# Cross-attention scores: one 128-row matmul for two heads in place of two 51-row matmuls side by side

## The chip, the cores and the metric

The kernel runs on one core of a Trainium2 chip. The metric is the device time of one execution in microseconds (us), lower is better. Names used below: PE is TensorE (PEld its weight loads), DVE is VectorE, ACT is ScalarE, POOL is GpSimd, SP is SyncE, whose queue issues the DMAs. SBUF is the on-chip memory of 128 partitions, PSUM the eight banks (512 fp32 wide) that PE writes.

## The reference, cut to what matters

The model is four transformer-like layers over 32 sequences of 100 tokens of width 128. Layers 0, 1 and 3 each hold self-attention over the 100 tokens, then cross-attention to a context of 1444 tokens per sequence, then an MLP. Layer 2 is a router with experts. The change touches the cross-attention of layers 0, 1 and 3 alone. In layer 0, for one sequence, this is

```python
q_c = _ln(x) @ W_qc + b_qc                       # 100 x 128
kv_c = _ln(context) @ W_kvc + b_kvc              # 1444 x 256
k_c, v_c = jnp.split(kv_c, 2, axis=-1)           # 16 heads of 8 each
c_attn_w = jax.nn.softmax(jnp.einsum('bhqd,bhsd->bhqs', q_c, k_c) * scale, axis=-1)
c_attn_out = jnp.einsum('bhqs,bhsd->bhqd', c_attn_w, v_c)
```

Layer 1 leaves out the normalization of the context, layer 3 does the same as layer 1 with its own weights.

## The kernel before, in words

**The stacks.** A head has only 8 dimensions, and fp32 accuracy is wanted from bf16 matmuls. So each query and key is split into three bf16 parts, and six products of parts are stacked along the contraction: 6 x 8 = 48 rows (`CROWS`). Three more rows carry the negative row maximum of the softmax, split in the same way, against ones in the keys: 51 rows (`CROWS_NEG`). The 16 heads are held as 8 pairs. The first head of a pair (`e = 0`) lies in partitions 0 to 63, the second (`e = 1`) in partitions 64 to 127 (`HALF = 64`). `kst` holds the keys [128, 8 pairs, 1444], `qst` the queries [128, 8 pairs, 100]. There are three of each, used in turn (`LAG = 3`).

**The loop.** `cross_attention_phase` runs over slots, one per sequence (32 per layer), and a slot runs over 12 tiles of 128 keys, called steps here (`kt`). In a step PE does, in this fixed order (`pe_slot`):

- the scores of the step, in two calls of `pe_scores` (4 pairs each, L1159): per pair two matmuls of 51 rows, with 128 keys as weights and 100 queries streaming, one in the upper and one in the lower half of the partitions; 16 matmuls in a step;
- two maxima tiles of the next sequence (`pe_max`, L1136): 48 rows, 100 queries as weights, 482 or 480 keys streaming, into a ring of three PSUM banks, which DVE reduces (L1295);
- the values of the step before (`pe_values`, L1176): 16 fp32 matmuls with 9 output rows each, which the trace records as 32;
- two more maxima tiles;
- in some steps preparation of later sequences in the same ring of banks: values (V0, V1, V2, L1119), transposed context (T0 to T2, L1105) and keys (K0 to K2, L1113), read by ACT. In layers 0 and 1 preparation stands behind steps 1 to 5 of a slot, in layer 3 behind steps 0, 1, 3, 4, 6 and 7 (`PREPS`). Step 8 has the transpose of the maxima (L1146).

**What orders it.** The order on each engine is written out by hand, and semaphores tie the engines: scores wait until ACT has taken the exponential two calls earlier (`exp_done`), since the scores alternate between two pairs of banks; a maxima or preparation tile waits until the tile three before it in the ring has been read (`pe_ring_free`); ACT's exponential (L1250) takes 800 columns from two banks. SP loads `kst` by one DMA and `qst` by 12 DMAs per slot (L1413), and the negative maxima by 6 (L1422).

Of the kernel before, what the change touches and what calls it, by code (L numbers as in the profile page):

```python
# [10 lines left out]
P = 128  # L11
B = 32
N = 100
# [971 lines left out]
def cross_attention_phase(g, wk, kb, wv, context):  # L985
# [16 lines left out]
    CUTS = [(0, S)] if normed else [(0, BANK), (BANK, 2 * BANK), (2 * BANK, S)]  # L1002
    ST_BANK, O_BANK, RING = 0, 4 * BANK, 5 * BANK
    TURN_KT = 8
    K_RUNS = ((0, 3), (3, 2), (5, 1))
    KW = 16 * 2 * len(K_RUNS)
    Q_SLOTS = ((0, 3), (3, 2), (5, 1))
# [12 lines left out]
    with ExitStack() as st:  # L1020
# [30 lines left out]
        st_full, exp_done, pv_done = sem("scores_full"), sem("exp_done"), sem("pv_done")  # L1051
        o_read, o_moved = sem("o_read"), slots("o_moved")
        ones, zeros, ctx_std, stacks_set = sem("ones"), sem("zeros"), sem("ctx_std"), sem("stacks_set")
        ones_written, ctx_kept = sem("ones_written"), sem("ctx_kept")
        set_up = 1 + 2 * LAG


# [65 lines left out]
        def pe_max(slot, x):  # L1123

            k, t = max_tile(slot, x)
            if k is None:
                return
            s, r = k.s, k.r
            if t == 0:
                wait(g.pe, k_loaded[s], 16 * (r + 1))  # L1130
                wait(g.pe, qst_loaded[s], 16 * 12 * (r + 1))
            pe_ring_free(slot, x)
            at = bank_of(x)
            e, c, j = t % 2, (t // 2) % 3, t // 6
            a, w, row0 = starts[c], widths[c], HALF * e
            nc.tensor.matmul(ps[0:N, at:at + w], g.qst[s][row0:row0 + CROWS, j, :], g.kst[s][row0:row0 + CROWS, j, a:a + w],  # L1136
                             start=True, stop=True).then_inc(m_full, 1)

        def pe_turn_max(slot):
# [8 lines left out]
        def pe_scores(k, n):  # L1148

            b, s, r = k.b, k.s, k.r  # L1150
            kt, hf = n // 2, n % 2
            if n == 0:
                wait(g.pe, neg_loaded[s], 16 * 6 * (r + 1))
            wait(g.pe, exp_done, H2 * b + n - 1)
            for jj in range(4):
                for e in range(2):
                    o = ST_BANK + (2 * hf + e) * BANK + N * jj
                    rows = slice(HALF * e, HALF * e + CROWS_NEG)
                    ins = nc.tensor.matmul(ps[0:kts[kt], o:o + N], g.kst[s][rows, 4 * hf + jj, 128 * kt:128 * kt + kts[kt]],  # L1159
                                           g.qst[s][rows, 4 * hf + jj, :], start=True, stop=True)  # L1160
            ins.then_inc(st_full, 1)

        def pe_values(k, kt):


            b, s, r = k.b, k.s, k.r
            if kt == 0:
                wait(g.pe, o_read, b)
                wait(g.pe, p_read, S1 * b + PREP_INDEX["V2"] + 1)
            wait(g.pe, exp_done, H2 * b + 2 * kt + 2)  # L1170
            for hf in range(2):
                for e in range(2):
                    for jj in range(4):
                        h, q = 8 * e + 4 * hf + jj, 32 * jj
                        o = O_BANK + N * (2 * e + hf)
                        ins = nc.tensor.matmul(ps[q:q + VW, o:o + N], vals[s][:, kt, h, :],  # L1176
                                               probs[kt % 2][hf][:, N * (4 * e + jj):N * (4 * e + jj) + N],
                                               start=(kt == 0 and hf == 0 and e == 0), stop=(kt == KT - 1),
                                               skip_group_check=True)
            ins.then_inc(pv_done, 1)  # L1180
# [219 lines left out]
        def sp_stacks(k):  # L1400
# [7 lines left out]
            for e in range(2):  # L1408
                for part, (first, copies) in enumerate(Q_SLOTS):
                    src = g.qx[b // per, e, part].rearrange("(d j) n -> d j n", j=PAIRS)[:, :, N * (b % per):N * (b % per) + N]  # L1410
                    for slot in range(first, first + copies):
                        at = HALF * e + HD * slot
                        sp.dma_start(g.qst[s][at:at + HD, :, :], src).then_inc(qst_loaded[s], 16)  # L1413

        def sp_negmax(k):
            b, s, r = k.b, k.s, k.r
            sp = g.sp
            wait(sp, neg_steps, 4 * b + 4)
            for e in range(2):
                for part in range(3):  # L1420
                    at = HALF * e + CROWS + part
                    sp.dma_start(g.qst[s][at:at + 1, :, :], nparts[8 * e:8 * e + 8, part, :]).then_inc(neg_loaded[s], 16)  # L1422

        def sp_keep_ctx(k):
            b, s, sp = k.b, k.s, g.sp
# [44 lines left out]
        with nc.Block() as block:  # L1470
# [56 lines left out]
            @block.gpsimd  # L1527
            def _(pool):
                g.pool = pool
                if normed:  # L1530
                    pool_norm(first)
                for b in range(-3, 1):
# [8 lines left out]
            def _(sp):  # L1541
# [3 lines left out]
                if normed:  # L1545
                    sp.wait_ge(stacks_set, 1)
                    for s in range(LAG):
                        for e in range(2):
                            rows = slice(HALF * e + CROWS, HALF * e + HALF)
                            sp.dma_start(g.kscr[s][rows, :], g.kst[0][rows, :, :].rearrange("p j n -> p (j n)")).then_inc(ones_written, 16)  # L1550
                    sp.wait_ge(ones_written, 16 * 2 * LAG)
                for b in range(-3, 1):
                    sp_slot(known(b))
                for i in range(loops):
# [407 lines left out]
def stack_scope(g, stack):  # L1962
# [1 line left out]
    nc = g.nc  # L1964
    g.serial += 1
    g.kst = [stack.enter_context(nc.sbuf_tensor(f"kst{s}_{g.serial}", [P, PAIRS, S], BF16)) for s in range(LAG)]
    g.qst = [stack.enter_context(nc.sbuf_tensor(f"qst{s}_{g.serial}", [P, PAIRS, N], BF16)) for s in range(LAG)]


def transformer_layer(g, a, pre, names, eps, l1):  # L1970
# [166 lines left out]
```

## Time and profile before

| | |
|---|---|
| Median of 3 runs | 5610.3 us (5598.22 to 5611.39) |
| Profiled execution, its own time | 5610.3 us |
| Its span (first to last instruction of the program) | 5608.5 us |
| PE / PEld / DVE / ACT / POOL busy | 84% / 52% / 69% / 52% / 26% |
| Mean granted clock of PE in the profiled execution | 0.881 of 2.4 GHz |

The share of busy time is over the whole span. The cross-attention loops run from about 440 to 1700, 2170 to 3370 and 4370 to 5510 us in the span and make up most of it. Between them lie self-attention, projections, the MLPs and layer 2, which the change leaves alone. A PE matmul's record is longer than the time until the next one may start, since matmuls are pipelined: spacing is read from start to start.

### The profile page before, as it was taken

The page shows a single profiled execution, that of the slowest core. Times are in us where ns is not written, and L with a number is a line of the kernel's source. Part 1 is how long each engine was busy: PE and PEld are TensorE (multiplying, and loading weights), DVE is VectorE, ACT ScalarE, POOL GpSimd, SP SyncE. Part 2 cuts the span into 40 slices and gives each one's busy share as a digit, 9 for nine tenths or more (in the row PEclk, how much of TensorE's full clock was granted, in tenths as well). Part 3 has the DMA queues.
Part 4 walks back from the last instruction along what each step waited for, and adds up shares of the span by engine and source line. Part 5 has one row for each costly group of instructions (what it writes and reads, how often), then busy time and mean ns, then how long its engine had stood idle before and what let it go on. Part 6 is the DMA issues. An engine that isn't in the chain of part 4 may idle for free. (4 is left out here: it accounts for less than half of the span.)

```text
span 5608.5 us, 168125 instructions
## 1 busy us (share of the span) xinstructions
PE 4687.2 (84%) x72434; PEld 2927.4 (52%) x72434; DVE 3878.7 (69%) x7814; ACT 2923.3 (52%) x4527; POOL 1466.7 (26%) x1189
## 2 busy tenths in 40 slices
PE   4858888889887676999999987888586799999987
PEld 2624555555553453555555553564363355555554
DVE  5547888888874554888888863555554688888883
ACT  2324666666664332666666663215323366666664
POOL 1024444444410103333333310000201333333320
PEclk6668999999998566999999998999766799999998
DMA  3425555555520436666666630540241555666640
GB/s 82 67 65 170 183 156 166 179 159 168 176 89 12 86 50 185 192 188 195 198 199 202 196 99 16 185 154 1 62 72 46 177 184 184 193 189 197 195 130 17
DMA packets 481664, 766.00 MB, mean 137 GB/s; under 512 B 144922, under 2 KB 381882, under 8 KB 468538
## 3 DMA queue, kind: packets, MB, share of 16 engines
q1 hardware_dynamic: 462394, 741.14, 44.5%
q10 hardware_dynamic: 18528, 14.11, 1.1%
q8 instruction: 571, 9.36, 0.7%
q14 instruction: 171, 1.40, 0.1%
HBM read 465.48 MB, written 287.75 MB: 134 GB/s over the span
## 5 line engine op out<-in xcount | busy, mean ns | idle before, releaser
L1295 DVE TENSOR_REDUCE maxima<-ps 100x1 f32<-100x482 f32 (+1 forms) x4608 | 2719.4, 649 | 654.0 <-PE ps L1136 643.2
L1250 ACT ACTIVATE probs<-ps 128x800 f32<-128x800 f32 (+1 forms) x2304 | 1784.9, 834 | 538.8 <-PE ps L1159 536.5
L1136 PE MATMUL ps<-kst,qst 48*100 48x482 bf16 (+1 forms) x4608 | 1256.4, 407 | 147.3 <-DVE maxima L1295 77.0
L1347 POOL TENSOR_TENSOR kparts<-kf,zero 128x512 bf16<-128x512 f32 (+2 forms) x448 | 545.1, 1217 | 1950.9 <-ACT kf L1222 1911.4
L1176 PE MATMUL ps<-probs,vals 128*9 128x100 f32 x36864 | 1039.0, 254 | 6.0 <-ACT probs L1250 1.1
L1176 PEld LDWEIGHTS ps<-probs,vals 128*9 128x9 f32 x36864 | 751.4, 92 | 262.3 <-issue 173.2
L1159 PE MATMUL ps<-qst,kst 51*128 51x100 bf16 x18432 | 698.1, 209 | 48.9 <-ACT probs L1250 24.0
L1136 PEld LDWEIGHTS ps<-kst,qst 48*100 48x100 bf16 x4608 | 402.8, 123 | 607.4 <-DVE maxima L1295 391.6
L1159 PEld LDWEIGHTS ps<-qst,kst 51*128 51x128 bf16 x18432 | 526.9, 97 | 331.3 <-issue 189.1
L1228 ACT ACTIVATE vals<-ps 128x512 f32<-128x512 f32 (+1 forms) x288 | 161.9, 562 | 488.7 <-PE ps L1119 488.7
L1113 PE MATMUL ps<-ctxT,perm_wk_L 128*128 128x512 f32 (+1 forms) x576 | 304.3, 631 | 58.6 <-DVE maxima L1295 32.6
L763 ACT ACTIVATE probs<-ps 100x800 f32<-100x800 f32 x192 | 159.7, 837 | 367.8 <-PE ps L711 363.1
L1222 ACT ACTIVATE kf<-ps,perm_b_L 128x512 f32<-128x512 f32 (+1 forms) x288 | 190.4, 661 | 282.3 <-PE ps L1113 272.8
L1378 POOL TENSOR_TENSOR kparts<-kf,kparts 128x512 bf16<-128x512 f32 (+2 forms) x224 | 304.8, 1361 | 17.6
L1374 POOL TENSOR_TENSOR kf<-kf,kparts 128x512 f32<-128x512 f32 (+2 forms) x224 | 304.7, 1360 | 17.6
L775 DVE TENSOR_REDUCE maxima<-ps 100x4 f32<-100x400 f32 x384 | 205.6, 570 | 139.6 <-PE ps L689 138.4
L1119 PE MATMUL ps<-wkv_L,ctxT 128*128 128x128 f32 (+1 forms) x1536 | 234.1, 298 | 31.9 <-DVE maxima L1295 28.8
L689 PE MATMUL ps<-kst 96*100 96x100 bf16 x1152 | 142.9, 287 | 130.9 <-DMA kst<-k_parts 102.7
L1119 PEld LDWEIGHTS ps<-wkv_L,ctxT 128*128 128x128 f32 (+1 forms) x1536 | 190.2, 195 | 86.7 <-DVE maxima L1295 71.9
L689 PEld LDWEIGHTS ps<-kst 96*100 96x100 bf16 x1152 | 118.3, 191 | 156.2 <-issue 104.5
L1105 PE MATMUL ps<-ident,ctok 128*128 128x128 f32 (+1 forms) x768 | 130.6, 291 | 79.1 <-POOL ctok L1360 42.0
L1113 PEld LDWEIGHTS ps<-ctxT,perm_wk_L 128*128 128x128 f32 x576 | 95.0, 195 | 160.2 <-DVE maxima L1295 109.9
(260 smaller groups left out, 4521.3 us busy)
## 6 DMA issues: line engine op xcount, KB each, us to landing
kst<-ctx_k_stack SPq DMA_DIRECT2D x96, 2888.0 KB
ctx_k_stack<-kparts SPq DMA_DIRECT2D x192, 541.5 KB
ctx_k_stack<-kparts SPq DMA_DIRECT2D x192, 361.0 KB
ctok<-in_ctx_dram SPq DMA_DIRECT2D x64, 704.0 KB
ctx_k_stack<-kparts SPq DMA_DIRECT2D x192, 180.5 KB
ctx_turned<-ctxT SPq DMA_DIRECT2D x32, 722.0 KB
cT<-ctx_turned SPq DMA_DIRECT2D x32, 722.0 KB, 5.6
ctxT<-ctx_turned SPq DMA_DIRECT2D x32, 722.0 KB
```

The lines of the kernel that those rows point to most:

```text
L689: ins = nc.tensor.matmul(ps[0:N, o:o + N], queries[s][0:SROWS, h // 2, q0:q0 + N], keys[0:SROWS, h // 2, k0:k0 + N], start=True, stop=True)
L775: nc.vector.tensor_reduce(maxima[:, t // 4, c:c + 4], ps[0:N, at:at + CH].rearrange("p (h k) -> p h k", h=4), AX.X, ALU.max).then_inc(m_re ...
L1113: ins = nc.tensor.matmul(ps[:, at:at + w], wk, turned[s][:, a:a + w], start=True, stop=True)
L1119: ins = nc.tensor.matmul(ps[0:n, at + 128 * q:at + 128 * q + 128], turned[s][:, 128 * kt:128 * kt + n], wv, start=True, stop=True)
L1136: nc.tensor.matmul(ps[0:N, at:at + w], g.qst[s][row0:row0 + CROWS, j, :], g.kst[s][row0:row0 + CROWS, j, a:a + w], start=True, stop=True). ...
L1159: ins = nc.tensor.matmul(ps[0:kts[kt], o:o + N], g.kst[s][rows, 4 * hf + jj, 128 * kt:128 * kt + kts[kt]], g.qst[s][rows, 4 * hf + jj, :], ...
L1176: ins = nc.tensor.matmul(ps[q:q + VW, o:o + N], vals[s][:, kt, h, :], probs[kt % 2][hf][:, N * (4 * e + jj):N * (4 * e + jj) + N], start=( ...
L1250: nc.scalar.activation(probs[kt % 2][hf][0:kts[kt], :].rearrange("p (k n) -> p k n", k=2), src, ACT.Exp).then_inc(exp_done, 1)
L1295: nc.vector.reduce_max(maxima[:, col:col + 1], ps[0:N, at:at + widths[c]], AX.X).then_inc(m_read, 1)
L1347: return nc.gpsimd.tensor_tensor(out, src, g.zero[0:src.shape[0], 0:1].to_broadcast(list(src.shape)), ALU.add)
L1374: nc.gpsimd.tensor_tensor(kf[:, a:z], kf[:, a:z], parts[:, 0, a:z], ALU.subtract).then_inc(split, 1)
L1378: nc.gpsimd.tensor_tensor(parts[:, 2, a:z], kf[:, a:z], parts[:, 1, a:z], ALU.subtract).then_inc(parts_ready, 1)
```

## The change

`qst` becomes [128, 8 pairs, 200]. The queries of the first head of a pair stand in columns 0 to 99 of partitions 0 to 63, those of the second in columns 100 to 199 of partitions 64 to 127; the rest is zero. The zeros are written once at the start of each cross-attention phase, by POOL, ahead of its other work, and SP waits for that before its first slot. `pe_scores` then does one matmul per pair over all 128 partitions with 200 columns streaming: the zeros drop the other head's keys. Both heads' scores land beside each other in one bank instead of in two, so `pe_values` reads the probabilities at `N * (2 * jj + e)`. Maxima tiles slice their own 100 columns as weights; otherwise they are as before.

```diff
             e, c, j = t % 2, (t // 2) % 3, t // 6
             a, w, row0 = starts[c], widths[c], HALF * e
-            nc.tensor.matmul(ps[0:N, at:at + w], g.qst[s][row0:row0 + CROWS, j, :], g.kst[s][row0:row0 + CROWS, j, a:a + w],
+            nc.tensor.matmul(ps[0:N, at:at + w], g.qst[s][row0:row0 + CROWS, j, N * e:N * e + N], g.kst[s][row0:row0 + CROWS, j, a:a + w],
                              start=True, stop=True).then_inc(m_full, 1)
...
             for jj in range(4):
-                for e in range(2):
-                    o = ST_BANK + (2 * hf + e) * BANK + N * jj
-                    rows = slice(HALF * e, HALF * e + CROWS_NEG)
-                    ins = nc.tensor.matmul(ps[0:kts[kt], o:o + N], g.kst[s][rows, 4 * hf + jj, 128 * kt:128 * kt + kts[kt]],
-                                           g.qst[s][rows, 4 * hf + jj, :], start=True, stop=True)
+                o = ST_BANK + (2 * hf + jj // 2) * BANK + 2 * N * (jj % 2)
+                ins = nc.tensor.matmul(ps[0:kts[kt], o:o + 2 * N], g.kst[s][0:KROWS, 4 * hf + jj, 128 * kt:128 * kt + kts[kt]],
+                                       g.qst[s][0:KROWS, 4 * hf + jj, :], start=True, stop=True)
             ins.then_inc(st_full, 1)
...
-                                               probs[kt % 2][hf][:, N * (4 * e + jj):N * (4 * e + jj) + N],
+                                               probs[kt % 2][hf][:, N * (2 * jj + e):N * (2 * jj + e) + N],
...
-                        at = HALF * e + HD * slot
-                        sp.dma_start(g.qst[s][at:at + HD, :, :], src).then_inc(qst_loaded[s], 16)
+                        at = QHALF * e + HD * slot
+                        sp.dma_start(g.qst[s][at:at + HD, :, N * e:N * e + N], src).then_inc(qst_loaded[s], 16)
...
-                    at = HALF * e + CROWS + part
-                    sp.dma_start(g.qst[s][at:at + 1, :, :], nparts[8 * e:8 * e + 8, part, :]).then_inc(neg_loaded[s], 16)
+                    at = QHALF * e + CROWS + part
+                    sp.dma_start(g.qst[s][at:at + 1, :, N * e:N * e + N], nparts[8 * e:8 * e + 8, part, :]).then_inc(neg_loaded[s], 16)
...
             def _(pool):
                 g.pool = pool
+                for s in range(LAG):
+                    nc.gpsimd.memset(g.qst[s][:, :, :], 0.0).then_inc(queries_zeroed, 1)
                 if normed:
                     pool_norm(first)
...
                     sp.wait_ge(ones_written, 16 * 2 * LAG)
+                sp.wait_ge(queries_zeroed, LAG)
                 for b in range(-3, 1):
                     sp_slot(known(b))
...
-    g.qst = [stack.enter_context(nc.sbuf_tensor(f"qst{s}_{g.serial}", [P, PAIRS, N], BF16)) for s in range(LAG)]
+    g.qst = [stack.enter_context(nc.sbuf_tensor(f"qst{s}_{g.serial}", [P, PAIRS, 2 * N], BF16)) for s in range(LAG)]
```

`QHALF` and `KROWS` are new names for 64 and 128. The order of PE's work in layer 0, from the key preparation behind step 4 to that behind step 5, before (L1113 key preparation, L1159 scores, L1136 maxima tiles, L1176 values; `x16` is a count, `128x100` the output's rows and columns):

```order
L1113 MATMUL ps<-ctxT,perm_wk_L 128x512
L1159 MATMUL ps<-qst_11,kst_11 128x100 x16
L1136 MATMUL ps<-kst_11,qst_11 100x482 x2
L1176 MATMUL ps<-probs_101,vals_101 9x100 x16
L1136 MATMUL ps<-kst_11,qst_11 100x482 x2
L1113 MATMUL ps<-ctxT,perm_wk_L 128x512
```

The same place with the change (line numbers shift by one or two):

```order
L1114 MATMUL ps<-ctxT,perm_wk_L 128x512
L1158 MATMUL ps<-qst_11,kst_11 128x200 x8
L1137 MATMUL ps<-kst_11,qst_11 100x482 x2
L1175 MATMUL ps<-probs_101,vals_101 9x100 x16
L1137 MATMUL ps<-kst_11,qst_11 100x482 x2
L1114 MATMUL ps<-ctxT,perm_wk_L 128x512
```

Nothing moves: 16 matmuls of 100 columns become 8 of 200 in the same place.

The steps that follow, on PE, have no preparation behind them. Before:

```order
L1159 MATMUL ps<-qst_11,kst_11 128x100 x16
L1136 MATMUL ps<-kst_11,qst_11 100x480 x2
L1176 MATMUL ps<-probs_101,vals_101 9x100 x16
L1136 MATMUL ps<-kst_11,qst_11 100x482 x2
L1159 MATMUL ps<-qst_11,kst_11 128x100 x16
L1136 MATMUL ps<-kst_11,qst_11 100x482 x2
L1176 MATMUL ps<-probs_101,vals_101 9x100 x16
```

With the change:

```order
L1158 MATMUL ps<-qst_11,kst_11 128x200 x8
L1137 MATMUL ps<-kst_11,qst_11 100x480 x2
L1175 MATMUL ps<-probs_101,vals_101 9x100 x16
L1137 MATMUL ps<-kst_11,qst_11 100x482 x2
L1158 MATMUL ps<-qst_11,kst_11 128x200 x8
L1137 MATMUL ps<-kst_11,qst_11 100x482 x2
L1175 MATMUL ps<-probs_101,vals_101 9x100 x16
```

Here too the order is the same; what is new is that a matmul over all 128 partitions now stands between matmuls over half of them.

## Rows read from the trace of the kernel before

**Rows 1.** The page, part 1: busy time and share of each engine, instructions.
```profile
PE 4687.2 (84%) x72434; PEld 2927.4 (52%) x72434; DVE 3878.7 (69%) x7814; ACT 2923.3 (52%) x4527; POOL 1466.7 (26%) x1189
```

**Rows 2.** Windows view, cross-attention of layers 0, 1, 3 (columns in first line).
```profile
core 0: us, PE busy (x) PEld busy (x) DVE busy (x) ACT busy (x) POOL busy (x), PEclk, DMA share, GB/s
475.60:1660.50 1184.90, 1059.95 (x20428) 659.87 (x20431) 1005.62 (x2415) 798.15 (x1118) 494.94 (x235) 0.96 0.52 161
2208.10:3332.50 1124.40, 1042.23 (x20440) 653.01 (x20439) 914.90 (x1674) 719.70 (x1032) 364.14 (x352) 0.97 0.60 189
4406.10:5469.40 1063.30, 976.65 (x20094) 610.84 (x20093) 918.27 (x1673) 666.60 (x947) 367.74 (x355) 0.98 0.58 180
```

**Rows 3.** Line L1301 (once per slot) in layers 0, 1, 3: first and last start.
```profile
L1301 DVE TENSOR_REDUCE rowmax<-maxima x32: 202/203/205, 475.6 to 1660.5; 100x16 f32<-100x48 f32 x32
...
L1301 DVE TENSOR_REDUCE rowmax<-maxima x32: 202/203/205, 2208.1 to 3332.5; 100x16 f32<-100x48 f32 x32
...
L1301 DVE TENSOR_REDUCE rowmax<-maxima x32: 202/203/204, 4406.1 to 5469.4; 100x16 f32<-100x48 f32 x32
```

**Rows 4.** Waits view, layers 0, 1, 3: us in total, times, longest.
```profile
DVE maxima L1295 <- PE ps L1136: 172.9, 206, 2.2
...
DVE maxima L1295 <- PE ps L1136: 204.4, 176, 3.0
...
DVE maxima L1295 <- PE ps L1136: 138.8, 205, 3.9
```

**Rows 5.** Timeline of step 5 with its preparation: start, length, engine, line, shapes, count.
```profile
735.10 0.53 PE L1159 MATMUL ps<-qst,kst 51*128 51x100 bf16 x16
735.48 0.37 PE L1136 MATMUL ps<-kst,qst 48*100 48x482 bf16 x2
735.77 0.88 PE L1176 MATMUL ps<-probs,vals 128*9 128x100 f32 x32
735.88 2.37 DVE L1295 TENSOR_REDUCE maxima<-ps 100x1 f32<-100x482 f32 x4 [0.76 <-PE ps L1136]
736.58 0.42 PE L1136 MATMUL ps<-kst,qst 48*100 48x482 bf16 x2
737.16 1.83 PE L1113 MATMUL ps<-ctxT,perm_wk_L 128*128 128x512 f32 x4 [0.16 <-DVE maxima L1295]
```

**Rows 6.** Timeline of the two steps behind it, without preparation.
```profile
738.92 0.53 PE L1159 MATMUL ps<-qst,kst 51*128 51x100 bf16 x16
739.70 4.65 DVE L1295 TENSOR_REDUCE maxima<-ps 100x1 f32<-100x480 f32 x8 [1.45 <-PE ps L1136]
740.63 0.86 PE L1159 MATMUL ps<-qst,kst 51*128 51x100 bf16 x16
741.14 0.20 PEld L1159 LDWEIGHTS ps<-qst,kst 51*128 51x128 bf16 x8 [0.30 <-ACT probs L1250]
742.93 0.53 PE L1159 MATMUL ps<-qst,kst 51*128 51x100 bf16 x16
```

**Rows 7.** Line L1159: ns min/median/max, first and last start, forms.
```profile
L1159 PE MATMUL ps<-qst,kst x18432: 201/204/289, 486.2 to 5496.2; 51*128 51x100 bf16 x182, 51*36 51x100 bf16 x17
```

**Rows 8.** Timeline of self-attention scores (200 columns), PE at full and at half clock.
```profile
287.27 0.55 PE L711 MATMUL ps<-kst 102*100 102x200 bf16 x4
...
132.41 0.90 PE L711 MATMUL ps<-kst 102*100 102x200 bf16 x4 [6.20 <-DMA kst<-nparts]
```

**Rows 9.** Line L711: ns min/median/max.
```profile
L711 PE MATMUL ps<-kst x576: 247/371/408, 132.4 to 4251.1; 102*100 102x200 bf16 x192
```

**Rows 10.** Groups by line with shapes: count | busy us, mean ns | idle before, releasers.
```profile
L1159 PEld LDWEIGHTS ps<-qst,kst 51*128 51x128 bf16 x16896 | 489.8, 98 | 309.7 <-issue 170.5 <-ACT probs L1250 60.6 <-DMA qst<-nparts 22.9
L361 POOL MEMSET kst<- 128x6400 bf16 x3 | 16.3, 5431 | 236.9 <-POOLq L264 236.9
L1358 POOL TENSOR_TENSOR ctok<-ctok,meanvar 128x1408 f32<-128x1408 f32 x32 | 81.5, 2547 | 137.4 <-DVE rstd L1282 137.4
```

More of the change, by code:

```diff
@@ L1004, in cross_attention_phase @@
     TURN_KT = 8
+    QHALF, KROWS = HALF, P
     K_RUNS = ((0, 3), (3, 2), (5, 1))
@@ L1053, in cross_attention_phase @@
         ones, zeros, ctx_std, stacks_set = sem("ones"), sem("zeros"), sem("ctx_std"), sem("stacks_set")
-        ones_written, ctx_kept = sem("ones_written"), sem("ctx_kept")
+        ones_written, queries_zeroed, ctx_kept = sem("ones_written"), sem("queries_zeroed"), sem("ctx_kept")
         set_up = 1 + 2 * LAG
```

## The prediction

> **What bounds the kernel now.** I read the totals first: PE is the busiest engine, DVE next [rows 1]. Shares over the whole span do not say who sets the pace, so I read the three cross-attention stretches by windows [rows 2]. They are 1184.9, 1124.4 and 1063.3 us, together 60% of the span. In each, PE is busy 89 to 93% and DVE 81 to 86% at 96 to 98% of the full clock, so the two share the bound. A slot takes 1184.9/31 = 38.2 us in layer 0, 36.3 in layer 1, 34.3 in layer 3 [rows 3].
>
> The waits say how they share it: DVE waits for a maxima tile 172.9, 204.4 and 138.8 us in the three layers [rows 4], 4 to 6 us of each slot. The timeline shows where. In a step with preparation behind it [rows 5] PE is the chain: scores from 735.10, maxima tiles from 735.48, values from 735.77, maxima tiles from 736.58, preparation from 737.16, and the next scores at 738.92. DVE has nothing queued, sits idle 0.76 us before its first tile and 1.45 us before the next step's [rows 5, 6]. The preparation itself waits for tiles that DVE has read, so whatever delays the first maxima tile delays the whole step: scores stand on the path there in full. In steps without preparation DVE runs eight reductions in 4.65 us without a gap [rows 6], 2.3 us a step. PE, when nothing holds it, passes such a step in 1.71 us (738.92 to 740.63); the next takes 2.30 us (740.63 to 742.93), DVE's pace. There scores are covered.
>
> **The matmuls themselves.** Sixteen score matmuls of 100 columns take 0.53 us from first start to last end; one is 0.204 long [rows 7]. That leaves 0.33 us for 15 spacings, 22 ns each, 44 ns for a pair of heads. But 100 columns at 2.4 GHz are 42 ns. So the two halves of the array take their columns at the same time, and a pair costs what one matmul costs. This is what the change gives up: it replaces two streams of 100 beside each other by one of 200.
>
> What 200 columns cost, the self-attention shows [rows 8, 9]: four matmuls in 0.55 us, one 0.247 long, leave 0.30 for three spacings, 101 ns on average; the columns alone are 200/2.4 = 83. Those four start after a matmul of another array shape, with their first weight load exposed. I take 86 ns, the columns and the same 2 to 3 ns that the pairs show, and count the entry by itself. At half clock the four take 0.90, with 371 for one, 176 ns a spacing against 167 for the columns. For one step of scores, four calls' worth of pairs in two calls of four: 8 x 45 = 0.36 us before, 8 x 86 = 0.69 after.
>
> The Trainium skill says the same from the other side (TensorE: Matmul & The Clock Gate, Part 3, Packing small matmuls): a matmul with few contraction rows takes as long as a full one, and the gain lies in running several in distinct row groups at once. The trace agrees with 44 ns per pair. By that rule the zeros buy nothing and the packing is undone; if rows rather than columns cost time, the 0.33 would not arise.
>
> **Entering and leaving the full array.** From scores to maxima tiles (both on half the rows) before: 0.38 us from 735.10 to 735.48, which is 0.36 of columns and 0.02. From two maxima tiles side by side (482/2.4 = 0.20) to values (another shape): 0.29, so 0.09. From values to maxima tiles: 0.81 from 735.77 to 736.58, where 32 records at (0.88 - 0.25)/31 = 20 ns make 0.65, so up to 0.16 [rows 5]. I take 0.09 for a change of shape and 0.02 for none, 0.07 more each; bounds 0 and 0.14. The change adds one between scores and maxima tiles in every step. Entering the scores, it adds one after maxima tiles, but removes one after preparation, which uses the full array already. So a step's scores cost more by:
> - after preparation: 0.33 + 0.07 - 0.07 = 0.33 us;
> - elsewhere: 0.33 + 0.07 + 0.07 = 0.47 us.
>
> The Trainium skill has the rule (TensorEngine Tiling, Key Properties) that a change of tiling mode, not of tile, drains the engine. The trace's 0.09 against 0.02 agrees. Without such a cost both lines would be 0.33, and the sum below 13 us smaller.
>
> **The sum.** Scores with preparation ahead of them: 5 per slot in layers 0 and 1, 6 in layer 3, in 32 slots each: 16 x 32 = 512, times 0.33 = 169 us, all on the path by rows 5. Elsewhere: 7, 7 and 6 per slot, 0.47 each. Their cover is DVE's 2.3 us a step against PE's 1.71, which becomes 2.18. That nearly fills it. A step in which PE is already held (by ACT, 0.30 us at 741.14 in [rows 6], or by DVE's other work) will let it through. Ends: 0 of 20, or 20 of 20, that is 0 to 301 us. The nearest row is DVE's unbroken 4.65 us, near the lower end; but PE needs its fast step to refill the ring after a run of preparation. I take one per slot: 96 x 0.47 = 45 us.
>
> Edits at nothing: the same 12 and 6 query DMAs per slot; their source already came in runs of 100, only the destination now steps. The probabilities that values read stand in another order, same size. ACT still takes 800 columns from two banks; its data is ready 0.17 us later per call (4 x 0.041), which ACT's own queue of exponentials covers (except in steps already counted). The maxima tiles' weights keep their 100 columns. Weight loads halve in number; they were hidden before and remain so, at 98 ns for 128 columns [rows 10], overlapped at 22 ns spacing. Three memsets on POOL of 1600 elements: 5.431 us for 6400 make 1.36 each, 4.1 per layer, 12 in all. In layer 0 the POOL norm queued behind them waits for DVE's statistics anyway (137.4 us in all, [rows 10]); SP holds its queue for them, with the two first context loads already out. I take 0, upper end 12.
>
> Sum: 169 + 45 = 214 us on the profiled execution's 5610.3, which is also the median of the runs: 5824 us. By layer, slots of 40.3, 38.4 and 36.7 us.
>
> **Rivals.**
> - *Hidden.* DVE is the bound in truth, and PE's longer scores fill PE's idle time. For: 4.65 us without a gap, 81 to 86% busy. Against: 0.76 and 1.45 us of DVE idle right behind score bursts. Time 5610 to 5622.
> - *Faster: PE is bound by its instruction count.* The changed kernel has 9216 fewer score matmuls and weight loads. The profile puts 170.5 us of PEld's idle time ahead of these loads to issue [rows 10], and 22 ns a record is short. If issue were the limit and each record cost 22 ns whatever its columns, 8 records would save 0.18 us a step: over 512 steps on the path 92 us, 5518. It decides if a 200-column matmul follows the last in under 45 ns. Against: rows 8 show 101, and half clock nearly doubles it, as columns do and issue does not.
> - *Dearer switches or exposed loads.* If every one of the eight costs 101 ns and a switch 0.16: after preparation 0.81 + 0.16 - 0.38 - 0.14 = 0.45; elsewhere 0.73. Then PE's step of 1.71 becomes 2.44, over DVE's 2.3, and all 20 others show 0.14, and one per slot the whole 0.73: 230 + 90 + 70 = 390 us, 6000.
> - *Half.* The clock: the mean over the stretches is 0.96 to 0.98 [rows 2], so 4 to 8% of the time runs at 1.2 GHz. A fuller PE may lose that less often; if all of it went, PE would gain 2 to 4% of 3373 us, some 100, of which the part on the path is less. Together with no exposed step elsewhere: 169 - 100 = 69 at the least, 5680.
>
> **How the numbers follow.** Forecast (5745 to 5910): 0.80. Hidden 0.04, faster 0.03, half 0.06, dearer 0.07. What this kernel's measurement can tell from no change is 0.3%, 17 us. Faster 0.03, same 0.04, slower 0.93. The range runs from 169 less some clock gained (135) to 300, past which only the dearer case lies: 5745 to 5910.
>
> **What would show it.** Right: L1158 (200 columns, 9216 matmuls) at 86 ns from start to start; 0.78 us from first scores to first maxima tile where it was 0.38; DVE's wait for maxima tiles up from 516 to about 730 us; slots of 40.3, 38.4, 36.7 us; steps without preparation at 2.2 to 2.3 us, so that the 1.71 us step is gone. Wrong: matmuls under 50 ns apart, or DVE's waits unchanged with slots as before (hidden), or steps without preparation above 2.4 us (dearer), or a granted clock of 1.00 with slots under 39.5 us in layer 0 (half).

## The result, and the profile after

The changed kernel takes 5787.2 us (median of 4 runs, 5784.2 to 5790.0) against 5604.3 us for the kernel before (4 runs, 5598.0 to 5611.4). The ratio is 1.0323, with a 95% interval of 1.0308 to 1.0337: 3.2% slower, 181 us on 5604 by the ratio and 183 by the medians. The forecast was 5824 us, a loss of 214 us.

Part 1 of the changed kernel's profile page answers to [rows 1], and its row of the score matmuls to [rows 7]:

```profile
PE 4939.3 (85%) x63218; PEld 3160.8 (55%) x63218; DVE 3879.1 (67%) x7814; ACT 2941.4 (51%) x4527; POOL 1483.5 (26%) x1198
...
L1158 PE MATMUL ps<-qst,kst 128*128 128x200 bf16 (+1 forms) x9216 | 999.1, 250 | 10.3 <-DMA qst<-nparts 4.1
```

PE issues 9216 matmuls fewer and is busy 252 us longer. DVE does the same work in the same time. The timeline of a step with key preparation behind it and of the two steps that follow (layer 0), which answers to [rows 5, 6]:

```profile
1041.07 0.85 PE L1158 MATMUL ps<-qst,kst 128*128 128x200 bf16 x8
1041.85 0.41 PE L1137 MATMUL ps<-kst,qst 48*100 48x482 bf16 x2
1042.19 0.88 PE L1175 MATMUL ps<-probs,vals 128*9 128x100 f32 x32
1043.00 0.41 PE L1137 MATMUL ps<-kst,qst 48*100 48x482 bf16 x2
1043.57 1.83 PE L1114 MATMUL ps<-ctxT,perm_wk_L 128*128 128x512 f32 x4 [0.16 <-DVE maxima L1294]
1045.24 0.85 PE L1158 MATMUL ps<-qst,kst 128*128 128x200 bf16 x8
1046.46 4.66 DVE L1294 TENSOR_REDUCE maxima<-ps 100x1 f32<-100x480 f32 x8 [1.80 <-PE ps L1137]
1047.51 0.86 PE L1158 MATMUL ps<-qst,kst 128*128 128x200 bf16 x8
1049.79 0.86 PE L1158 MATMUL ps<-qst,kst 128*128 128x200 bf16 x8
```

Eight matmuls last 0.85 us with 0.25 for the last one: seven spacings of 86 ns. From the scores to the maxima tiles it takes 0.78 us (1041.07 to 1041.85), where it took 0.38. DVE's idle time ahead of the next step's first tile is 1.80 us where it was 1.45. The fast step of 1.71 us is gone: the two steps without preparation take 2.27 and 2.28 us, and DVE still runs its eight reductions without a gap, as before (4.66 us).

The three cross-attention stretches, by windows (us, PE, PEld, DVE, ACT, POOL busy, PEclk, DMA share, GB/s), answer to [rows 2, 3]:

```profile
483.40:1723.60 1240.20, 1143.72 (x17484) 733.63 (x17487) 1005.05 (x2416) 804.12 (x1118) 496.70 (x235) 0.99 0.50 154
2266.60:3451.60 1185.00, 1122.39 (x17482) 732.05 (x17485) 916.57 (x1673) 723.07 (x1032) 365.75 (x353) 0.99 0.57 179
4525.70:5646.60 1120.90, 1059.07 (x17138) 689.54 (x17141) 917.67 (x1673) 672.00 (x947) 368.96 (x355) 0.99 0.54 170
```

They grew by 55.3, 60.6 and 57.6 us, 173.5 of the profiles' 176.3. DVE's wait for a maxima tile (waits view of each stretch), which answers to [rows 4], grew from 516 to 705 us:

```profile
DVE maxima L1294 <- PE ps L1137: 232.7, 192, 3.0
...
DVE maxima L1294 <- PE ps L1137: 265.1, 193, 2.5
...
DVE maxima L1294 <- PE ps L1137: 206.9, 223, 2.9
```

**Slots at full clock.** The mean slot hides that the granted clock of PE was not the same in both kernels. Here are two slots in a row in the kernel before, twice in layer 0, then in layers 1 and 3 (first and last start of the line that runs once a slot), and the granted clock of the two stretches of layer 0 in the windows view:

```profile
L1301 DVE TENSOR_REDUCE rowmax<-maxima x3: 202/203/204, 629.7 to 705.3; 100x16 f32<-100x48 f32 x3
L1301 DVE TENSOR_REDUCE rowmax<-maxima x3: 203/204/204, 705.3 to 783.2; 100x16 f32<-100x48 f32 x3
L1301 DVE TENSOR_REDUCE rowmax<-maxima x3: 202/203/204, 2463.8 to 2535.5; 100x16 f32<-100x48 f32 x3
L1301 DVE TENSOR_REDUCE rowmax<-maxima x3: 203/203/203, 4825.1 to 4892.0; 100x16 f32<-100x48 f32 x3
```

```profile
629.70:705.30 75.60, 67.40 (x1346) 41.93 (x1337) 65.30 (x160) 52.73 (x75) 33.62 (x17) 1.00 0.56 170
705.30:783.20 77.90, 70.03 (x1346) 43.72 (x1339) 65.53 (x161) 52.84 (x75) 33.69 (x17) 0.96 0.54 166
```

The same work takes 75.6 us at a granted clock of 1.00 and 77.9 us at 0.96. The changed kernel, in layers 0, 1 and 3:

```profile
L1300 DVE TENSOR_REDUCE rowmax<-maxima x3: 203/203/204, 688.0 to 768.7; 100x16 f32<-100x48 f32 x3
L1300 DVE TENSOR_REDUCE rowmax<-maxima x3: 203/203/203, 2384.7 to 2461.6; 100x16 f32<-100x48 f32 x3
L1300 DVE TENSOR_REDUCE rowmax<-maxima x3: 203/203/204, 4890.9 to 4963.3; 100x16 f32<-100x48 f32 x3
```

| us per slot | layer 0 | layer 1 | layer 3 |
|---|---|---|---|
| before, mean over 31 | 38.2 | 36.3 | 34.3 |
| before, at full clock | 37.8 | 35.85 | 33.45 |
| changed, mean over 31 | 40.0 | 38.2 | 36.2 |
| changed, at full clock | 40.35 | 38.45 | 36.2 |
| forecast | 40.3 | 38.4 | 36.7 |

The forecast was added to the mean slots before, so the mean slots of the changed kernel are its counterpart; it lies above all three of them, and that it meets the slots at full clock in layers 0 and 1 is chance.

The loss at full clock is 2.55, 2.6 and 2.75 us a slot, 245 us over 3 x 31 slots. Of that, 71 us did not arrive, since the stretches grew by 173.5 only. Before, the stretches are 52 us longer than 31 slots at full clock (1184.9 - 31 x 37.8 = 13, then 13 and 26); after, they are 19 us shorter. Where these 71 us lie can be read slot by slot, from the starts of the same line and the granted clock of each slot in the windows view. All three layers together, us above or below slots at full clock:

| | before | changed |
|---|---|---|
| first slot | 6 | 9 |
| the next 27, granted clock below 1.00 | 42 (24 of 81 slots) | 0 (no slot) |
| the next 27, granted clock 1.00 | 8 | -1 |
| last three | -4 | -27 |
| sum | 52 | -19 |

In the last three slots preparation runs out, since no later sequence needs it: in layer 0 before, the last matmul of key preparation starts at 1582.6 us, and the last of the 31 (a slot is counted here from step 8 to step 8) has none at all. Its windows, first before (layer 0), then changed (layer 0), then layer 3 of a kernel with half-array scores that kept the full clock there (the one with the short transpose first, below):

```profile
1623.90:1660.50 36.60, 31.73 (x643) 19.98 (x635) 29.77 (x54) 18.59 (x25) 0.00 (x0) 0.79 0.04 10
1690.80:1723.60 32.80, 29.50 (x555) 19.08 (x551) 29.61 (x56) 18.84 (x26) 0.00 (x0) 1.00 0.04 11
5438.60:5471.10 32.50, 27.70 (x657) 17.06 (x657) 29.71 (x55) 18.79 (x25) 0.00 (x0) 1.00 0.05 13
```

At full clock this last one takes 32.5 us with half-array scores and 32.8 to 32.9 with full-array ones. So of the 23 us between -4 and -27 about half is a loss that never stood there, and half is the clock; 11 and 12 us is an estimate from the last three slots that kept the full clock. All this is read from one execution of each kernel. With the storage alone (first experiment), whose slots at full clock are those of the kernel before, the sum of the column is about 40 instead of 52.

### The profile page after: what moved, and what is told of

It is laid out like the page before. It is cut to its first block and busy times, and to the rows that moved or that the text cites. A ratio compares the mean times of both kernels' runs of the same rounds, so it can differ in the third digit from the quotient of the medians.

```text
span 5784.8 us, 149703 instructions
## 1 busy us (share of the span) xinstructions
PE 4939.3 (85%) x63218; PEld 3160.8 (55%) x63218; DVE 3879.1 (67%) x7814; ACT 2941.4 (51%) x4527; POOL 1483.5 (26%) x1198
## 5 line engine op out<-in xcount | busy, mean ns | idle before, releaser
L1137 PE MATMUL ps<-kst,qst 48*100 48x482 bf16 (+1 forms) x4608 | 1101.4, 412 | 101.2 <-DMA qst<-cross_q_parts 49.3
L1175 PE MATMUL ps<-probs,vals 128*9 128x100 f32 x36864 | 1012.1, 250 | 5.5 <-ACT probs L1249 0.8
L1158 PE MATMUL ps<-qst,kst 128*128 128x200 bf16 (+1 forms) x9216 | 999.1, 250 | 10.3 <-DMA qst<-nparts 4.1
L1158 PEld LDWEIGHTS ps<-qst,kst 128*128 128x128 bf16 (+1 forms) x9216 | 761.4, 98 | 264.1 <-issue 152.8
L1175 PEld LDWEIGHTS ps<-probs,vals 128*9 128x9 f32 x36864 | 734.1, 90 | 255.1 <-issue 225.7
L1137 PEld LDWEIGHTS ps<-kst,qst 48*100 48x100 bf16 x4608 | 335.3, 119 | 616.6 <-DVE maxima L1294 325.9
L1114 PE MATMUL ps<-ctxT,perm_wk_L 128*128 128x512 f32 (+1 forms) x576 | 305.6, 633 | 61.4 <-DVE maxima L1294 32.9
L1120 PE MATMUL ps<-wkv_L,ctxT 128*128 128x128 f32 (+1 forms) x1536 | 227.8, 293 | 36.6 <-DVE maxima L1294 33.2
```

The costliest lines, as they stand in the source:

```text
L1114: ins = nc.tensor.matmul(ps[:, at:at + w], wk, turned[s][:, a:a + w], start=True, stop=True)
L1120: ins = nc.tensor.matmul(ps[0:n, at + 128 * q:at + 128 * q + 128], turned[s][:, 128 * kt:128 * kt + n], wv, start=True, stop=True)
L1158: ins = nc.tensor.matmul(ps[0:kts[kt], o:o + 2 * N], g.kst[s][0:KROWS, 4 * hf + jj, 128 * kt:128 * kt + kts[kt]], g.qst[s][0:KROWS, 4 * hf ...
```

## The experiments

One theory stood at first, with three rivals. *Columns*: two half-array matmuls stream 100 columns each at the same time, one full-array matmul streams 200, and the difference stands on PE's path wherever preparation precedes. The rivals are the storage, the matmul count, and the changes of array shape. Ratios are to the kernel before on the same chip. To compare kernels beyond their ratios, the slots at full clock serve, read as above; the rows of layer 1 in four of them stand together behind the sixth experiment.

**Storage alone.** Wide stacks, zeros, waits and DMA destinations as changed, scores and probabilities as before:

```diff
-                o = ST_BANK + (2 * hf + jj // 2) * BANK + 2 * N * (jj % 2)
-                ins = nc.tensor.matmul(ps[0:kts[kt], o:o + 2 * N], g.kst[s][0:KROWS, ...], g.qst[s][0:KROWS, 4 * hf + jj, :], ...)
+                for e in range(2):
+                    o = ST_BANK + (2 * hf + e) * BANK + N * jj
+                    rows = slice(HALF * e, HALF * e + CROWS_NEG)
+                    ins = nc.tensor.matmul(ps[0:kts[kt], o:o + N], g.kst[s][rows, ...], g.qst[s][rows, 4 * hf + jj, N * e:N * e + N], ...)
```

The values read the probabilities in the old order again, too.

> The changed kernel with its wide query stacks, zeros, memsets, wait and stepped DMA destinations, but the scores again as 16 half-array matmuls of 100 columns in the old banks. Theory (columns on PE's path): as the kernel before, ratio 0.999 to 1.002, 78 us or less of the 183 remain and most likely under 5; DVE's first slots at most 4 us later for the memsets. Rival (storage: stepped destinations, memsets, wider tiles cost the time): at least half of the loss stays, 5690 us or more.

Measured: ratio 0.9988 (0.9968 to 1.0009). Slots at full clock 37.75, 35.85, 33.35 us. The storage costs nothing that can be told from noise; the loss lies in the matmuls. Counting these edits at nothing is borne out.

**Full array, 100 columns each.** The same columns in twice as many matmuls:

```diff
-                ins = nc.tensor.matmul(ps[0:kts[kt], o:o + 2 * N], ..., g.qst[s][0:KROWS, 4 * hf + jj, :], ...)
+                for e in range(2):
+                    o = ST_BANK + (2 * hf + jj // 2) * BANK + 2 * N * (jj % 2) + N * e
+                    ins = nc.tensor.matmul(ps[0:kts[kt], o:o + N], ..., g.qst[s][0:KROWS, 4 * hf + jj, N * e:N * e + N], ...)
```

> The changed kernel, but each 200-column matmul as two full-array matmuls of 100 columns each (16 again instead of 8, same storage, same PSUM places). Theory (columns decide): 16 x 44 ns is 0.70 us as 8 x 86 is 0.69, so the same time as the changed kernel within 15 us, about 5790, slots of 40.5, 38.5, 36.3 us. Rival (each full-array matmul and its weight load has a fixed price of 80 ns or more, whatever its columns): 16 x 86 = 1.4 us of scores a step, steps without preparation at 2.9 us, 6100 us or more.

Measured: 5816.8 us, ratio 1.0379 (1.0359 to 1.0400); slots 40.55, 38.7, 36.55. That is 0.2, 0.25 and 0.35 us a slot over the changed kernel, about 25 us in all (31 by the two ratios), where at most 15 were expected. Timeline of this kernel:

```profile
1041.49 0.88 PE L1159 MATMUL ps<-qst,kst 128*128 128x100 bf16 x16
```

Sixteen matmuls of 100 columns last 0.88 us, so (0.88 - 0.20)/15 = 45 ns each, and eight of 200 last 0.85. Count costs little; columns decide. This also bears on the rival of the prediction in which fewer instructions make the kernel faster: at equal columns, halving their number saves 0.2 to 0.35 us of a slot of 36 to 41.

**Every pair twice.** The kernel before with doubled columns and no new change of array shape (an edit of the kernel before):

```diff
-                for e in range(2):
+                for e in (0, 1, 0, 1):
```

> The kernel before, with every score matmul issued twice in a row over the same result (32 half-array matmuls a step, 16 pairs), storage and banks as before. It doubles the columns that a step streams and adds no change of array shape. Theory: 16 x 45 = 0.72 us of scores, all of it on the path after preparation; slots of about 40.0, 38.0, 35.7 us and the granted clock at 1.00 in the loops as in the changed kernel; 5760 to 5780 us. Rival (changes of array shape make the loss, columns are hidden behind DVE): under 5640 us.

Measured: 5806.0 us, ratio 1.0360 (1.0339 to 1.0381), above the expected 5780. Slots at full clock are 39.95, 38.05 and 35.85, as forecast: 2.15, 2.2 and 2.4 us for the columns alone. What was wrong is that the other slots would look like these. The stretches take 1246.4, 1189.9 and 1126.8 us, more than those of the changed kernel, whose slots at full clock are longer. In layers 0 and 1 the granted clock did not stay at 1.00 (8 and 4 of the 27 slots between the first and the last three are below it, 24 us in all). In layer 3 it did, and yet many slots take 36.3 to 37.1 us instead of 35.85; the cause of that stays open.

**Full array, half the columns.** Changes of array shape as changed, columns as before; the second head of every pair is left out, and ACT reads what stands there. The start of the phase now zeroes all of PSUM ahead of the bank of the outputs as well, so that ACT finds zeros. The kernel leaves out half of the scores, and its output is not that of the reference:

```diff
-                ins = nc.tensor.matmul(ps[0:kts[kt], o:o + 2 * N], ..., g.qst[s][0:KROWS, 4 * hf + jj, :], ...)
+                ins = nc.tensor.matmul(ps[0:kts[kt], o:o + N], ..., g.qst[s][0:KROWS, 4 * hf + jj, 0:N], ...)
```

> The changed kernel, but each matmul streams the 100 columns of the first head of its pair alone: 8 full-array matmuls of 100 columns a step. The scores of every second head are left out; ACT reads what stands in those columns. Columns as before the change (0.36 us a step), changes of array shape as in the changed kernel. Theory: shape changes alone are worth 0 to 25 us, so 5600 to 5630 us. Rival (shape changes make the loss): 5700 us or more.

Measured: 5629.1 us, ratio 1.0047 (1.0028 to 1.0065). Slots 38.35, 36.35 and 33.85: 0.55, 0.5 and 0.4 us for the changes of shape alone. With the columns alone that makes 2.7, 2.7 and 2.8, where the changed kernel lost 2.55, 2.6 and 2.75. To within 0.15 us a slot the loss is the sum of the two, and columns are four fifths of it. The timeline of layer 0 shows a place where the changes of shape get through, the first step without preparation:

```profile
1059.36 0.52 PE L1158 MATMUL ps<-qst,kst 128*128 128x100 bf16 x8
1061.29 0.74 PE L1158 MATMUL ps<-qst,kst 128*128 128x100 bf16 x8
```

It takes 1.93 us, where it took 1.71 before and takes 2.27 in the changed kernel.

**Full array only where no preparation precedes.** From here on the form of the scores is chosen per step (`behind_preps` holds the steps that preparation precedes):

```diff
+        whole = lambda k, kt: kt not in behind_preps
...
+                if whole(k, kt):
+                    (one 128-row matmul of 200 columns)
+                    continue
+                (two half-array matmuls)
```

> The scores as one 128-row matmul of 200 columns only in the steps that no preparation precedes (7 a slot in layers 0 and 1, 6 in layer 3); in the steps behind preparation as two half-array matmuls, as before. Storage as in the changed kernel. Theory: these steps carry a part of the loss, 0.4 to 0.9 us a slot at full clock, slots of 38.5, 36.6, 33.9 us without a clock drop, and in exchange the granted clock stays at 1.00 for longer: 5600 to 5650 us. Rival (PE is the bound in all steps): half of the change's loss, 5690 us or more. Rival (all hidden): not above the kernel before.

Measured: 5618.8 us, ratio 1.0050 (1.0035 to 1.0066); slots 38.4, 36.45, 34.15, so 0.6, 0.6 and 0.7 us. The granted clock is 0.99 in all three stretches, where it was 0.96 to 0.98. The window of layer 0:

```profile
474.80:1660.90 1186.10, 1086.21 (x18723) 679.82 (x18726) 1006.44 (x2415) 802.31 (x1118) 496.08 (x235) 0.99 0.52 161
```

**Full array only behind preparation.** `whole = lambda k, kt: kt in behind_preps`.

> The complement: one 128-row matmul of 200 columns only in the steps behind preparation (5, 5 and 6 a slot), two half-array matmuls elsewhere. Theory: most of the loss at full clock, about 2.0, 2.0 and 2.4 us a slot, slots of 39.8, 37.9, 35.8 us, clock drops as in the kernel before or fewer: 5750 to 5800 us. Rival (only steps without preparation matter, where PE and DVE are level): under 5680 us.

Measured: 5763.7 us, ratio 1.0310 (1.0271 to 1.0348); slots 39.75, 37.85, 35.65, so 1.95, 2.0 and 2.2 us. The two parts add up to the changed kernel's loss, 2.55, 2.6 and 2.9 against 2.55, 2.6 and 2.75. The clock does not come back in layer 0, though PE is busier there than before; in layers 1 and 3 it is 0.99. The window of layer 0:

```profile
479.30:1731.90 1252.60, 1130.25 (x19200) 719.41 (x19199) 1006.40 (x2415) 801.25 (x1118) 495.18 (x235) 0.96 0.49 152
```

Layer 1 at full clock in four of these kernels (first and last start, over two slots, of the line that runs once a slot). Every pair twice:

```profile
L1301 DVE TENSOR_REDUCE rowmax<-maxima x3: 203/203/204, 3158.6 to 3234.7; 100x16 f32<-100x48 f32 x3
```

Full array, half the columns:

```profile
L1300 DVE TENSOR_REDUCE rowmax<-maxima x3: 203/204/204, 2697.8 to 2770.5; 100x16 f32<-100x48 f32 x3
```

Full array where no preparation precedes:

```profile
L1311 DVE TENSOR_REDUCE rowmax<-maxima x3: 203/203/203, 2898.6 to 2971.5; 100x16 f32<-100x48 f32 x3
```

Full array behind preparation:

```profile
L1311 DVE TENSOR_REDUCE rowmax<-maxima x3: 203/203/203, 2582.9 to 2658.6; 100x16 f32<-100x48 f32 x3
```

Half of each difference is a slot: 38.05, 36.35, 36.45, 37.85 us, against 35.85 before and 38.45 changed.

**The short transpose first.** In the changed kernel the step behind T1 and T2 lost more than its neighbours. Timeline of the changed kernel, PE, at that place:

```profile
1036.18 1.49 PE L1106 MATMUL ps<-ident,ctok 128*128 128x128 f32 x8 [0.36 <-DVE maxima L1294]
1037.60 0.86 PE L1158 MATMUL ps<-qst,kst 128*128 128x200 bf16 x8
```

And of the kernel before:

```profile
730.67 1.49 PE L1105 MATMUL ps<-ident,ctok 128*128 128x128 f32 x8 [0.36 <-DVE maxima L1295]
731.92 0.56 PE L1159 MATMUL ps<-qst,kst 51*128 51x100 bf16 x15
```

From the first transpose to the scores it is 1.42 us after and 1.25 before. The last transpose of this group has 36 rows only. The test, in the kernel before:

```diff
-                for q, kt in enumerate(range(4 * i, 4 * i + 4)):
+                for q, kt in sorted(enumerate(range(4 * i, 4 * i + 4)), key=lambda x: kts[x[1]]):
```

> The kernel before, with the transposes of the last, short group of context (T2: 128, 128, 128 and 36 keys) issued with the short one first. In the changed kernel the step behind T1, T2 lost 0.6 us against 0.3 in its neighbours. Theory: before the change the half-array scores could start while the 36-row transpose, itself only on the upper rows, still ran (S at its start); a full-array transpose last makes them wait: step 3 of a slot grows from 3.49 to about 3.65 us in layer 0 and from 3.11 to 3.27 in layer 1, layer 3 (no transposes) stays. Rival (the 0.6 comes from elsewhere): step 3 unchanged.

Timeline of this kernel, PE, same place:

```profile
735.14 1.49 PE L1105 MATMUL ps<-ident,ctok 128*128 128x128 f32 x8 [0.35 <-DVE maxima L1295]
736.57 0.54 PE L1159 MATMUL ps<-qst,kst 51*128 51x100 bf16 x16
```

Now it is 1.43 us with half-array scores too. With the 36-row transpose last, half-array scores start 0.17 us sooner; full-array scores lose that. It is 0.17 us a slot in layers 0 and 1, 11 us in all. The slots of this kernel are 37.9, 36.05 and 33.45: 0.1 and 0.2 us longer in layers 0 and 1, and none in layer 3, which has no such transposes in its loop. The kernel was run once (5609.4 us), so its total says nothing; the reading rests on these durations. In the changed kernel this step lost 0.6 us and its neighbours 0.3 to 0.4; the 0.17 is over half of that difference.

**Can the clock be had without the columns?** Where no preparation precedes, full-array scores cost 0.6 to 0.7 us a slot and came with a higher clock. Three kernels looked for a cheaper subset of steps. First only the last two slots of each layer: `whole = lambda k, kt: k.b >= B - 2`.

> One 128-row matmul of 200 columns only in the last two of the 32 slots of each layer, two half-array matmuls in the 30 others. In the kernel before the last slot takes about 35 us with PE at half clock for part of it, in the changed kernel 30.8 at full clock. Theory (the changed kernel gets clock back there): the last slot becomes 31 us, total 8 to 14 us below the kernel before, 5593 to 5599. Rival (the shorter last slot has another cause than the form of the scores): same as before within 5 us.

Measured: ratio 1.0021 (0.9989 to 1.0054), the same as before. The theory's 8 to 14 us did not come. In its profile the last slot but one does take 29.7 and 29.8 us in layers 0 and 1, as in the changed kernel, where it took 34.0 and 33.2 before (from the last exponential of the slot ahead to its own). But the clock falls in the slot ahead instead, in layer 0 for 17 us from 1614.8. From the last start but two of the line that runs once a slot to the last exponential of the last slot but one, layer 0 takes 77.3 us before, 77.0 here and 72.9 in the changed kernel. So the form of these scores moved the drop and did not remove it, as far as one execution tells. Then steps 7 to 10: `whole = lambda k, kt: kt in (9, 10) or (kt in (7, 8) and kt not in behind_preps) or k.b == B - 1`.

> One 128-row matmul of 200 columns in steps 9 and 10 of every slot, in steps 7 and 8 of layers 0 and 1, and in the whole last slot of each layer; half-array pairs elsewhere. From the steps of the changed kernel against before: step 9 +0.42, step 10 -0.32, steps 7 and 8 about -0.1, so about nothing a slot at full clock (37.8 to 37.9, 35.9 to 36.0, 33.4 to 33.6 us). Theory (the clock comes back where the full-array scores stand): most clock drops in the loops gone, 10 to 35 us below the kernel before, ratio 0.994 to 0.998. Rival (clock drops stay unless nearly every step is changed, or the rhythm of the slot alone sets them): ratio 0.999 to 1.003.

Measured: 5603.5 us, ratio 1.0002 (0.9986 to 1.0018), no gain, as the rival had it. Windows of its three stretches:

```profile
479.40:1664.50 1185.10, 1068.95 (x19460) 668.31 (x19463) 1006.88 (x2416) 800.01 (x1118) 495.70 (x235) 0.98 0.52 161
2206.10:3319.10 1113.00, 1044.27 (x19460) 662.92 (x19463) 915.31 (x1673) 721.45 (x1032) 366.66 (x354) 0.99 0.60 191
4396.90:5466.00 1069.10, 983.47 (x19614) 619.78 (x19613) 919.38 (x1673) 666.55 (x947) 367.70 (x355) 0.97 0.57 179
```

Against [rows 2], layer 1 is 11.4 us shorter and its clock 0.99 instead of 0.97. Layer 0 is level: its slots are 38.1 at full clock, 0.3 longer. Layer 3 is 5.8 longer at 0.97. The same with steps 9 to 11: `whole = lambda k, kt: kt in (9, 10, 11) or k.b == B - 1`.

> The same with steps 9, 10 and 11 of every slot and the last slot. Step 11 costs 0.25 us more in all layers, so slots of about 38.1, 36.2, 33.7 us, 22 us in all; it stands right before the second place of the clock drops, 8 to 9 us behind the transpose of the maxima. Theory: these drops go, the first kind (right behind that transpose) stays: 5590 to 5615 us, ratio 0.998 to 1.002. Rival: no drop goes, ratio 1.004.

Measured: 5634.5 us, ratio 1.0055 (1.0034 to 1.0076), above the expected 5615 and the rival's 1.004. No kind of clock drop went, and in layer 0 they cost more: 44 us between the first and the last three slots, where it was 15. Its window:

```profile
484.10:1703.10 1219.00, 1105.75 (x19720) 692.12 (x19719) 1008.62 (x2416) 798.12 (x1118) 494.90 (x235) 0.94 0.51 157
```

None of the kernels beats the one before.

## Why the prediction was right, and where its terms were off

- **The stream.** 86 ns from start to start and 0.78 us from scores to maxima tiles came as chosen: the self-attention rows [rows 8, 9] gave 101 at most and the columns 83 at least, and the choice between them was right.
- **Scores behind preparation: 169 us forecast, 197 measured** (1.95, 2.0, 2.2 us a slot, times 32), by the kernel that changes these alone. The last slots of a layer have less or no preparation, so both figures are too high for the whole layer. Part of the rest is the short transpose, 11 us: I had counted leaving the preparation as a change of shape saved, always, and at this place half-array scores had started 0.17 us sooner than full-array ones.
- **Scores elsewhere: 45 forecast, 61 measured** (0.6, 0.6, 0.7). That about one score burst of the slot gets through, and not all seven, was a choice between 0 and 301 us; the runs put it at 1.3. That it came so near is in part luck.
- **Changes of shape: priced with 13 us, measured 46** (0.55, 0.5, 0.4 a slot). This cuts the same loss another way and does not come on top of the 258 below. Before, 0.24 us passed from the second pair of maxima tiles to the scores (740.39 to 740.63 in the kernel before), after, 0.35 (1047.16 to 1047.51): 0.11 for one change, where 0.07 was taken, inside the bounds of 0 and 0.14. Wrong was also how many of them count: the fast step takes 1.93 instead of 1.71 us with them alone, and 0.5 us a slot is four or five of them, not two.
- **The clock: the step that failed.** The sum was made of durations at full clock, but set on a profile in which the clock was not full, and what the change gives back there was left at zero, as a rival of 0.06. By the table of slots it was 42 us in the slots between the first and the last three, and some 12 in the last three, 54 us of the 71. The rest of the 71 is not the clock: about 11 us are a loss counted in last slots that have little or no preparation (the prediction too counts 5 or 6 scores behind preparation in all 32 slots), and 9 us are slots that took longer at a full clock before; the first slots, 3 us dearer, go the other way. 197 + 61 = 258 at full clock, less 71, make the 181 measured to within 6. So two terms were too small by 44, 71 us were left out, and they partly cancelled in 214: that 5824 came within 37 us is in part luck. With the two terms as measured and nothing given back the sum would have been 5868, also inside the range.
- **Storage, memsets, DMAs at nothing:** right, ratio 0.9988. The nine memsets take 12.5 us of POOL, and the profile shows nothing that waits for them.
- **A reading.** The waits of [rows 4] are 4.5 to 6.6 us a slot over 31 slots, not 4 to 6; nothing hangs on it.
- **The rivals.** *Hidden* fell because the slots at full clock grew by over 2.5 us; *faster by count* because full-array matmuls of 100 and 200 columns take 45 and 86 ns; *dearer* by 86 ns where it needed 101. *Half* named the term that was missing, and had it act on a smaller loss.

What brings the clock back was not settled. The rows show the granted clock: 0.96 to 0.98 before, 0.99 after, in all stretches. In the kernel before it falls to 0.5 of full, 1.2 GHz, at step 0 of a slot in layer 0 (values there last 1.52 us instead of 0.88), behind a wait of PE for ACT; first the window, then the timeline:

```profile
715.00:720.00 5.00, 4.60 (x74) 2.90 (x71) 3.57 (x8) 3.08 (x5) 4.25 (x3) 0.66 0.96 231
715.70 0.39 PE L1159 MATMUL ps<-qst,kst 51*128 51x100 bf16 x8
716.33 0.52 PE L1159 MATMUL ps<-qst,kst 51*128 51x100 bf16 x8 [0.24 <-ACT probs L1250]
716.65 0.60 PE L1136 MATMUL ps<-kst,qst 48*100 48x480 bf16 x2
717.18 1.52 PE L1176 MATMUL ps<-probs,vals 128*9 128x100 f32 x32
```

In layer 0 the kernels narrow it down. Of the 27 slots between the first and the last three, 13 are below 1.00 before; 8 with every pair twice, 12 with full-array scores of half the columns, 19 with full-array scores behind preparation only. None is with full-array scores of all columns in the steps that no preparation precedes, whether the other steps have them (changed kernel, full array with 100 columns) or not. So neither the columns, nor the changes of shape, nor more work for PE behind preparation was enough by itself there; in layers 1 and 3 all three brought the clock to 0.99.

In layer 3 a wait for a DMA goes with it. The scores of step 0 wait for the DMA of the negative maxima, which is issued at step 8 (waits view of that stretch, before):

```profile
PE ps L1159 <- DMA qst<-nparts: 9.5, 9, 3.3
```

After:

```profile
PE ps L1158 <- DMA qst<-nparts: 0.2, 1, 0.2
```

The longest of these waits, before:

```profile
4489.05 0.85 PE L1159 MATMUL ps<-qst,kst 51*128 51x100 bf16 x16 [3.34 <-DMA qst<-nparts]
4490.23 1.52 PE L1176 MATMUL ps<-probs,vals 128*9 128x100 f32 x32
```

Before, all four slots below 1.00 between the first and the last three of layer 3 have such a wait at step 0, of 0.61, 1.16, 1.65 and 3.34 us, and the clock falls within 2 us of its end; five more waits (0.15 to 1.09 us) have no fall. A slower slot gives that DMA more time. That the wait brings the fall, and that the slower slot removes the wait, is argued from these rows and was not tested.

## What to carry to other kernels

Here two matmuls on different halves of the array's rows took the time of one (44 ns for a pair of 100 columns, 86 for one matmul of 200). Stacking them into one full-array matmul with zeros doubles the streamed columns and saves only instructions. Price a loss on PE in the steps where its follower sits idle behind it, and test the split by giving one part of the steps the new form at a time: here the parts added up to the whole. Compare a profile's durations with stretches at the same granted clock; a sum made at full clock leaves out what a change gains or loses in granted clock, here some 54 us of 245, and which change gains it was not foreseeable from the length of its work alone. Look at the first and last iterations of a loop by themselves: a loss per iteration need not stand there.

## What the hardware did that I had not expected

- With every pair issued twice, each half of the array streams 200 columns a pair of heads, as the full array does in the changed kernel, yet the clock fell to half in some slots of layer 0 (41.4 us where a full-clock slot has 39.95), while the changed kernel's slots in the loop stayed level at 40.35.
- In the kernel with full-array scores of half the columns, changes of array shape alone cost 0.4 to 0.55 us a slot, though each is only 0.1 us and seven or more stand in steps that DVE paces.
- Half-array scores start 0.17 us sooner when the transpose ahead of them is the one of 36 rows; full-array scores do not.
